# The last five steps of a cross-attention pipeline, written out in an order of their own

## What was changed

The loop over t ends at the last batch (`range(4, B)`), and what steps t = B to B + 4 did is written out for ScalarE, VectorE and PE, with b = LAST = 31 and in another order. On PE, the halves of the input products are taken apart, and other products stand between them; `statistics` of batches 29 and 30 move behind products of batch 31. `variance` gets one more wait, for the last four batches. The loops of SyncE and GpSimd stay as they are, and so does every operation.

```diff
--- before.py
+++ after.py
@@ -416,7 +416,7 @@
             copy_r(0)
             copy_cross(2)
 
-            for t in range(4, B + LAGS):
+            for t in range(4, B):
                 exponential(t - 3)
                 normalise(t - 3)
                 gain_and_shift(t - 5)
@@ -426,6 +426,29 @@
                 output(t - 5)
                 copy_cross(t - 1)
                 round_half(t, 1)
+
+            b = LAST
+            exponential(b - 2)
+            normalise(b - 2)
+            scale_bk(b - 1)
+            gain_and_shift(b - 4)
+            copy_r(b - 2)
+            output(b - 4)
+            exponential(b - 1)
+            copy_cross(b)
+            normalise(b - 1)
+            scale_bk(b)
+            copy_r(b - 1)
+            gain_and_shift(b - 3)
+            output(b - 3)
+            exponential(b)
+            normalise(b)
+            copy_r(b)
+            gain_and_shift(b - 2)
+            output(b - 2)
+            gain_and_shift(b - 1)
+            output(b - 1)
+            output(b)
 
         @block.vector
         def _(dve):
@@ -586,6 +609,9 @@
             def variance(b):
                 if not live(b):
                     return
+                if b >= LAST - 3:
+
+                    dve.wait_ge(rstd_ready, b - 1)
                 dve.wait_ge(nvar_ready, b + 1)
                 nc.vector.tensor_scalar(veps[:, b % 2:b % 2 + 1], nvar[:, b % 2:b % 2 + 1], -1.0, EPS,
                                         ALU.mult, ALU.add).then_inc(veps_ready, 1)
@@ -649,6 +675,59 @@
                 variance(t - 4)
                 add_gram(t - 1)
                 invert_sum(t - 2)
+
+            b = LAST
+            copy_sum(b - 1)
+            statistics_of(b - 3, 0)
+            rest_half(b, 1)
+            add_query_bias(b - 1)
+            statistics_of(b - 3, 1)
+            aggregate(b - 3)
+            fold_matrix(b - 2)
+            minimum(b - 1)
+            deviation(b - 3)
+            pivot_column(b - 2)
+            square(b - 3)
+            invert_sum(b - 1)
+            negative_variance(b - 3)
+            variance(b - 3)
+            copy_sum(b)
+            weighted_shift(b - 3)
+            add_gram(b)
+            statistics_of(b - 2, 0)
+            add_query_bias(b)
+            fold_matrix(b - 1)
+            statistics_of(b - 2, 1)
+            minimum(b)
+            shift_by_pivot(b - 2)
+            pivot_column(b - 1)
+            invert_sum(b)
+            aggregate(b - 2)
+            statistics_of(b - 1, 0)
+            deviation(b - 2)
+            square(b - 2)
+            statistics_of(b - 1, 1)
+            negative_variance(b - 2)
+            variance(b - 2)
+            fold_matrix(b)
+            shift_by_pivot(b - 1)
+            aggregate(b - 1)
+            pivot_column(b)
+            deviation(b - 1)
+            weighted_shift(b - 2)
+            square(b - 1)
+            statistics_of(b, 0)
+            negative_variance(b - 1)
+            shift_by_pivot(b)
+            weighted_shift(b - 1)
+            variance(b - 1)
+            statistics_of(b, 1)
+            aggregate(b)
+            deviation(b)
+            square(b)
+            negative_variance(b)
+            variance(b)
+            weighted_shift(b)
             last_output()
 
         @block.tensor
@@ -794,6 +873,33 @@
                 scores(t - 2)
                 statistics(t - 4)
                 transpose_cross(t - 1)
+
+            b = LAST
+            input_product(b - 3, 0)
+            query(b - 1)
+            input_product(b - 3, 1)
+            softmax_product(b - 2)
+            gram(b, 0)
+            value_product(b - 2)
+            scores(b - 1)
+            gram(b, 1)
+            input_product(b - 2, 0)
+            statistics(b - 3)
+            transpose_cross(b)
+            softmax_product(b - 1)
+            input_product(b - 2, 1)
+            query(b)
+            value_product(b - 1)
+            scores(b)
+            input_product(b - 1, 0)
+            input_product(b - 1, 1)
+            softmax_product(b)
+            statistics(b - 2)
+            value_product(b)
+            input_product(b, 0)
+            statistics(b - 1)
+            input_product(b, 1)
+            statistics(b)
 
 
 # ---- launch: one core; inputs and outputs as the reference has them ----
```

## The computation

```python
q = (Wq @ y + bq).reshape(B, H, Dh, -1)
k = (Wk @ y + bk).reshape(B, H, Dh, -1)
v = (Wv @ x + bv).reshape(B, H, Dh, Lx)
scores = einsum('bhdl,bhel->bhde', q, k) / sqrt(E)
attn = softmax(scores, axis=-1)
out = einsum('bhde,bhel->bhdl', attn, v).reshape(B, E, Lx)
o = Wo @ out + bo + x
mu, var = mean(o, axis=(1, 2)), var(o, axis=(1, 2))
return (o - mu) * rsqrt(var + EPS) * gn_w + gn_b
```

## Where the time went without the edit

| | |
|---|---|
| median of 3 runs | 169.4 us (169.04 to 169.99) |
| profiled execution, its own time | 168.99 us |
| its span | 167.0 us |
| PE busy | 156.0 us, 93% |
| VectorE (DVE) busy | 151.8 us, 91% |
| ScalarE (ACT) busy | 139.0 us, 83% |
| GpSimd (POOL) busy | 98.3 us, 59% |
| from 158 to 162 us: PE, DVE, ACT busy | 1.73, 2.61, 1.78 of 4.00 us |

### Its profile

The page is one execution under the profiler, slowest core; times in us unless marked ns, Lnnn a source line. Parts: engine busy times, 40 slices in busy tenths (PEclk is TensorE's granted clock), DMA queues, the critical chain, the costliest instruction groups (busy, mean ns, idle before and its releaser), DMA issues. The chain is left out here.

```text
span 167.0 us, 3898 instructions
## 1 busy us (share of the span) xinstructions
PE 156.0 (93%) x932; PEld 121.3 (73%) x932; DVE 151.8 (91%) x686; ACT 139.0 (83%) x354; POOL 98.3 (59%) x162
## 2 busy tenths in 40 slices
PE   7998999999999999999999999999999999998720
PEld 7895878777777788887777778878777777785400
DVE  1888899999999999999999999999999999987761
ACT  3883499999999999999988989999999999976441
POOL 3049266776666677667766666666777666651110
PEclk9999999999999999999999999999999999999995
DMA  5999759899999999999999989998999977733233
GB/s 189 411 399 421 282 204 303 332 308 367 360 338 315 294 341 363 362 339 355 353 335 358 300 266 362 399 345 283 368 373 339 368 305 258 251 126 128 105 150 126
DMA packets 14278, 50.85 MB, mean 305 GB/s; under 512 B 1712, under 2 KB 1712, under 8 KB 14256
## 3 DMA queue, kind: packets, MB, share of 16 engines
q1 hardware_dynamic: 13824, 50.08, 82.9%
q10 hardware_dynamic: 432, 0.53, 0.9%
HBM read 33.82 MB, written 16.78 MB: 303 GB/s over the span
## 5 line engine op out<-in xcount | busy, mean ns | idle before, releaser
L657 PE MATMUL o_ps<-x_sb,m_sb 128*128 128x512 f32 x124 | 60.9, 613 | 0.0
L657 PE MATMUL g_ps<-hl_sb 128*128 128x258 f32 x256 | 46.4, 304 | 0.0
L449 DVE TENSOR_TENSOR hl_sb<-y_sb,hl_sb 128x512 fp32r<-128x512 f32 x64 | 44.0, 692 | 0.0
L324 ACT CAST hl_sb<-y_sb 128x512 fp32r<-128x512 f32 x64 | 40.0, 629 | 2.0 <-DMA y_sb<-in_ctx_dram 2.0
L542 DVE BATCH_NORM_STATS2 bn<-o_ps 128x6 f32<-128x512 f32 x62 | 40.2, 687 | 1.5 <-PE o_ps L657 1.5
L398 ACT ACTIVATE out_sb<-o_ps,shift,gain 128x1024 f32<-128x1024 f32 x31 | 37.5, 1210 | 0.1
L251 POOL TENSOR_TENSOR lsuma<-hl_sb 128x256 f32<-128x256 f32 x30 | 21.9, 730 | 25.2 <-DVE hl_sb L449 25.2
L657 PEld LDWEIGHTS g_ps<-hl_sb 128*128 128x128 f32 x256 | 34.9, 191 | 0.3 <-DVE hl_sb L449 0.2
L262 POOL TENSOR_TENSOR lsumb<-hl_sb 128x256 f32<-128x256 f32 x30 | 21.9, 730 | 18.7 <-DVE hl_sb L449 18.7
L657 PEld LDWEIGHTS o_ps<-x_sb,m_sb 128*128 128x128 f32 x124 | 21.2, 191 | 14.8 <-issue 14.8
L292 POOL TENSOR_TENSOR rstd<-veps,nhalf 128x1 f32<-128x1 f32 x32 | 17.6, 550 | 12.6 <-DVE veps L590 12.6
(11 more groups left out here) (75 smaller groups left out, 290.7 us busy)
## 6 DMA issues: line engine op xcount, KB each, us to landing
y_sb<-in_ctx_dram SPq DMA_DIRECT2D x32, 512.0 KB, 6.1
x_sb<-in_x_dram SPq DMA_DIRECT2D x32, 512.0 KB, 7.0
out_dram<-out_sb SPq DMA_DIRECT2D x31, 512.0 KB, 6.1
w_in<-in_weights_dram ACTq DMA_DIRECT2D x1, 256.0 KB, 5.4
out_dram<-out_sb ACTq DMA_DIRECT2D x1, 256.0 KB, 2.6
out_dram<-out_sb SPq DMA_DIRECT2D x1, 256.0 KB, 2.8
cols<-in_columns_dram ACTq DMA_DIRECT2D x1, 3.0 KB, 3.5
```

The lines of the kernel that those rows point to most:

```text
L324: nc.scalar.copy(hl_sb[:, b % SLOTS, chunks, 0:C], y_sb[:, b % SLOTS, chunks, :]).then_inc(h_ready, 1)
L449: nc.vector.tensor_tensor(hl_sb[:, b % SLOTS, chunks, C:2 * C], y_sb[:, b % SLOTS, chunks, :], hl_sb[:, b % SLOTS, chunks, 0:C].bitcast(F3 ...
L657: return nc.tensor.matmul(dst, lhsT, rhs, start=start, stop=stop, **more)
```

## Forecast, written ahead of the run

In the last 22 us no engine is full; batch 31's chain between PE and VectorE or ScalarE, and queues ahead of it, bound the kernel. 1.0 back, 1.0 regained, 0.35 gained, 0.3 spent: about -0.1 us, giving 169.2 us, range 168.2 to 170.3.

## On the chip

New time over old: 0.996, so close to no change.

The kernel after takes 168.66 us (median of 15 runs) against 169.35 us for the kernel before in the same rounds: a ratio of 0.996, 95% interval 0.9942 to 0.9979. In a second set of rounds the same kernel came out at 168.73 against 169.22 us, ratio 0.9965 (0.9951 to 0.9978). The intervals put the gain at 0.4 to 1.0 us. A ratio here is an estimate over all executions, so it need not be the quotient of the two medians. The profiled execution took 168.41 us, with a span of 166.4 us.

What follows compares the result with a forecast made beforehand.

Steps and rivals of the forecast that it cites:

- within 0.5%: Whole kernel: the predicted case of a time within 0.5% of the kernel before; chance 0.52.
- 1.0 back: PE: half an input product (0.98 us) ahead of batch 31's transpose moves the transpose, at 148.44, back about 1 us.
- 1.0 regained: PE: batch 31's query no longer stands behind both halves of batch 29's product, which regains 1.0 us.
- 0.35 gained: PE, behind the softmax product: the last input product's first half starts near 157.0 instead of 157.38, 0.3 to 0.4 us earlier.
- 0.3 spent: End: statistics product between the input halves (about 0.2 us), four small VectorE operations between statistics halves; 0.3 us spent again.
- Most of this is given back: PE: batch 29's product halves now straddle the transpose, so most of the transpose's 1 us delay is regained.
- The scores of batch 31 come 0.1 us later and its minimum 0.3 us later: Batch 31: scores 0.1 us later; minimum, formerly at 152.78, 0.3 us later, behind a 0.69 us statistics half.
- The softmax product of batch 31 stays near 154.9 or comes 0.1 us before: PE, after both halves for batch 30: softmax product reached near 154.9, as in the old kernel, or 0.1 us before.
- The last input product starts 0.3 to 0.4 us earlier: PE: ahead of the statistics product, its first half starts once its matrix is folded, near 157.0 instead of 157.38.
- The second statistics half of batch 31 comes between 0.3 us earlier and 0.3 us later: VectorE: second statistics half, at 159.38 before, moves by at most 0.3 us either way.
- The strongest way to the other side: End: output 30 over 1 us later, its 512 KB store beside the last halves, batch 31's minimum later: together 170.5 us.
- One wait is added, on a reciprocal root two batches old, which has long been done: Added wait on a reciprocal root already long done; no work removed, and no cost entered in the sum.

## Review

### Why the time was as forecast, and which sizes were off

The forecast was 169.2 us with a range of 168.2 to 170.3 us, and "within 0.5%" as the likeliest case; 168.66 us lies in the range, and a ratio of 0.996 to the kernel before within 0.5%. The direction was right, and the place in part: the whole gain was forecast behind the softmax product of batch 31, and about a third of it was made ahead of it. The size was wrong: the terms of the sum (1.0 back, 1.0 regained, 0.35 gained, 0.3 spent) leave 0.05 us, which the sum calls 0.1, and 0.5 to 0.7 us were measured. That the time still lies in the range owes much to its width of 2.1 us, and "within 0.5%" was met narrowly: the interval of the ratio, 0.9942 to 0.9979, takes in 0.995.

Times below that are called later or earlier are counted from the mark, the start of the input product of batch 28, which is the last work of PE that both kernels do at the same place (144.09 us before, 144.15 after).

**The main cause.** On PE, a statistics product of one batch no longer stands ahead of an input product of the next, in two places. In the old order PE idled 0.88 us ahead of the statistics product of batch 30, although the matrix of batch 31's input product was ready at 156.69 (156.54 + 0.15), 0.48 us before that statistics product started. It idled 0.29 us ahead of the one of batch 29, with the input product of batch 30 behind it. With only the statistics product of batch 30 moved in the kernel before, behind the first half of the last input product, it took 168.86 against 169.18 us (ratio 0.9978), and 168.77 us with VectorE's order fitted to it; with both products moved, and the few calls of VectorE and ScalarE that depend on them, and the halves of the other input products left together as they were, 168.52 against 169.22 us (ratio 0.9952), while the whole change gave 168.73 us in the same rounds. With the statistics product of batch 30 put back ahead of the last input product in the kernel after, it took 169.59 against 169.18 us, more than the kernel before; the trace shows 0.20 us of that at VectorE, whose new order has four small operations between its last two statistics halves. By "TensorE: Matmul & The Clock Gate" in the Trainium skill, section "The mechanism", matmuls start and end in program order; the trace of the kernel before agrees, where the input product starts at 157.38, only after the statistics product of 157.17.

**Half an input product, put ahead of the transpose of batch 31, moves the transpose back by about 1 us.** Right: 0.98 us.

**Most of this is given back, as only one half of the input product of batch 29 is left between the transpose and the query of batch 31.** Right, and it was given back in full: the minimum of batch 31 came 0.03 us earlier. With the half put behind the transpose the kernel took 169.1 against 169.18 us for the kernel before, so nearly all of the gain was lost, since the transpose could move forward by 0.06 us only (PE idled 0.51 us ahead of the statistics product in front of it, for an operand from VectorE) and the query product then came 0.65 us later.

**The scores of batch 31 come 0.1 us later and its minimum 0.3 us later, because of the statistics half ahead of it.** Wrong: they came 0.09 and 0.03 us earlier. The half on VectorE started at 152.20 and the scores product ended at 152.61, so most of the half fell into VectorE's wait for the scores. The forecast charged 0.2 us for it (0.3 less 0.1); from the end of the scores to the minimum it was 0.20 us (152.61 to 152.81) against 0.14 us before (152.64 to 152.78), so it cost 0.06 us.

**The softmax product of batch 31 stays near 154.9 or comes 0.1 us before.** Mis-sized: 0.32 us earlier. PE's queue, not the softmax chain, set it: in the kernel before, ScalarE had finished the softmax at 154.37 (153.97 + 0.40), 0.57 us before the product of 154.94. The softmax product stood behind the input product of batch 30, and that behind the statistics product of batch 29. The prediction didn't count that the statistics product of batch 29 leaves that place. With both moves made alone it came 0.60 us earlier, 0.10 us behind the end of the softmax, which leaves little more to gain there; in the kernel after, 0.29 us went into a wait of the batch 30 product for the output of batch 28 (its idle time ahead of 152.89 us), as that output started 0.43 us later from the mark than before (151.54 against 151.05).

**The last input product starts 0.3 to 0.4 us earlier.** Right in mechanism, mis-sized: 0.95 us earlier. The move of the statistics product of batch 30 alone, with the softmax product where it had been, was worth 0.62 us. In that run the input product started 0.06 us after its matrix was ready; with the matrix of the kernel before, ready at 156.69, this makes 156.75, and not near 157.0 as forecast. The other 0.33 us match the 0.32 us by which the softmax product came earlier.

**The second statistics half of batch 31 comes between 0.3 us earlier and 0.3 us later, as the statistics product stands between the halves and four small operations ahead of it on VectorE.** Outside what was said: 0.70 us earlier. The loss from the first half to here was 0.25 us, near the 0.3 us that the sum spent again; what was missing is the larger gain handed down to it. At this place the order on VectorE mattered little once PE's was changed: with the statistics product of batch 30 moved on PE alone the kernel took 168.86 us, with VectorE's order as well 168.77 us.

**The strongest way to the other side: the later store of output 30 beside the last halves.** It had output 30 over 1 us later and the minimum of batch 31 later too, for 170.5 us. Output 30 ended 0.64 us later, at 161.33 us, and the minimum 0.03 us earlier. From the last store's issue to the end of the span it was 3.30 us (163.10 to 166.4), against 3.33 us before (163.67 to 167.0). With output 30 a further 0.92 us later (162.33 us, in the run with the statistics product of batch 30 put back), it was again 3.33 us. The store cost nothing that shows.

**One wait is added, on a reciprocal root two batches old, which has long been done.** It had long been done, as said, but the wait was put at nothing and seems to cost something. Where the variance stands directly behind the operation it needs, it starts 0.31 us after it without the added wait (batch 29 with both moves alone, 155.18 to 155.49) and 0.38 us with it (batch 29 in the kernel after, 155.61 to 155.99). For batch 31 it is 0.39 us in the kernel after (160.66 to 161.05) against 0.33 us before (161.30 to 161.63), although the weighted shift no longer stands between. So about 0.06 us of the gain may be lost there; no run takes the wait out alone.

### What to carry to other kernels

In the drain of this pipeline the engines were not full, and the order of PE's queue set the time. In such a drain look, on the engine with in-order products, for one of an older batch with idle time ahead of it that stands in front of the youngest batch's next link, and put it behind that link; here two such moves, with what depends on them, gave the whole gain of a rewrite of five steps. An operation that falls into a wait of its engine is charged only for what sticks out of the wait (0.06 of 0.69 us here). And what a queue move gives is counted from when the operand behind it is ready, and followed down every later link: the forecast missed the first move and sized the second at 0.35 instead of 0.62 us.

### What was not expected

Half an input product ahead of the transpose of the youngest batch, 1 us on PE, was free in the new order, and putting it behind the transpose cost 0.38 us of span (22.63 against 22.25 us from the mark). And one line of order, the statistics product ahead of or behind the first half of the last input product, was worth 0.92 us of span in the kernel after (23.17 against 22.25 us) but 0.35 us in the kernel before (22.91 against 22.56 us), for two reasons. In the kernel before, the operand of the statistics product came sooner after the softmax product (2.08 against 2.46 us), so the line delayed the input product by 0.62 and not by 0.94 us. And there VectorE does the four small operations of batch 30 ahead of both of its last statistics halves, so the first half started no earlier for the move (14.41 against 14.44 us) and the second only 0.28 us earlier; in the new order, with those operations between the halves, they started 0.92 and 0.90 us earlier.

Left open: what the added wait alone costs, as no run takes it out of the kernel after. The traces, one of each, put both moves alone 0.17 us of span ahead of the whole change, 0.09 us of it at the second statistics half and 0.06 us more at the variance, where that wait stands; the times of the two kernels don't tell them apart.
